# The products of the attention scores in four pieces, with the three passes of V's projection between them

## The chip, the cores and the metric

The kernel runs on one core of a Trainium2 chip. The metric is device microseconds of that core for one execution. TensorE (PE; its weight loads stand in rows of their own, PEld) multiplies out of on-chip memory into eight accumulator banks; VectorE (DVE) and ScalarE (ACT) read these banks, GpSimd (POOL) doesn't; SyncE (SP) issues the DMAs. Each engine works through its own list of instructions in order and waits on semaphores where it needs another's result.

## The reference, cut to what matters

```
xn = layernorm(X)                                  # X: 8 x 512 x 128
for i in range(6):                                 # the deep branch, width 128
    y = shift_tokens(x)                            # half of the channels come from the token before
    q, k, v = split(y @ Wqkv[i], 3)                # 16 heads of 64
    q, k = l2norm(q) * qs, l2norm(k) * ks          # then rotary, with tables
    # windows of 32 queries; each sees its own 32 keys and the 32 before
    sim = mask(8 * q @ k.T); out = softmax(sim) @ v
    x = out @ Wo[i] + x
    z = layernorm(shift_tokens(x)) * g + b
    a, gate = split(z @ W1[i] + b1, 2)             # 341 each
    x = (a * gelu(gate)) @ W2[i] + b2 + x
out = X + causal_attention(xn, Wq, Wk, Wv) + x
```

## The kernel before, in words

The time lies in the six layers of the deep branch: 6 layers x 8 batch entries = 48 bodies, each of 8 units, one after the other, written out by hand for each engine. A unit is 128 tokens and 8 of the 16 heads; `n` (0 to 7) is its place in the body. The work is a software pipeline: while unit u is projected, units before it are at later stages. The lags say how many units later a stage comes: V's projection `V_LAG` 2, the transposes of q and k and the scores `T_LAG` 7, the transposes of the softmax numerators `P_LAG` 9, the products with v and the transposes of their result 10, the output projection 12. The feed-forward part of the body before last is spread over certain `n`.

What TensorE does in a unit, in this order (`body` under `block.tensor`):

1. project q (line 464: three passes of 128x512, because each factor is split into a high and a low part), transpose q (line 471, four 128x128 blocks), project k, transpose k;
2. `attend` (line 510): for 8 heads and 4 windows a product on a part of the array, 64 rows by 32 columns;
3. at n = 3 the transposes for the layer norm, at even n the output projection (line 586), at n = 1, 3, 5 a chunk of the feed-forward (line 522), at n = 7 its down projection (line 549);
4. transpose the softmax numerators (line 471, `dsub`; called the p transposes here), project v (line 464 again), transpose the attention output (line 471, `o_sb`; the o transposes);
5. at n = 6 the layer norm's second transposes (`xt`), at n = 1, 3, 7 another chunk of the feed-forward (line 522);
6. `scores`: two products that write the window mask into the two score banks (line 483), then 32 small products (line 489), which the profile records as 64, since each float32 product is made in two.

Three accumulator banks (`T_BANK`) go round among everything that is transposed and V's projection. `T_USES` lists the uses of a body in order; use i takes bank i modulo 3, and `t_free` makes TensorE wait until the copy of the third use before has emptied it.

VectorE in a unit: a piece of the reciprocal square roots, the rotary product of q (line 923), sums of squares (line 932), then `o_sb` = attention output times reciprocal sum (line 1057), sums, the same for k, and at the end the maximum of the scores (line 1108) and their difference (line 1112), on which the next unit's `attend` waits. At n = 7 it adds the result of the down projection to the state (lines 1082 and 1083); the feed-forward chunk at the end of that unit waits for it.

ScalarE in a unit: exponential (line 729), copy and square of q (lines 703 and 706), copies of the transposed q and k (lines 738 and 746), copy of the transposed numerators (line 764), copy and square of k, copy of V (line 775), at even n the high part of x (line 684), copy of the transposed output (line 800), copies of feed-forward gates (line 718). At the end of n = 1 the Gelu (line 805), with a table load ahead of it and another one for the exponential behind it.

Of the kernel before, what the change touches and what calls it, by code (L numbers as in the profile page):

```python
# [43 lines left out]
TILES = SEQ // 128  # L44
UPB = 2 * TILES
BODIES = DEPTH * BATCH
NUNITS, NTILES = BODIES * UPB, BODIES * TILES
# [11 lines left out]
def build(nc, X, Wq, Wk, Wv, Wqkv, q_scale, k_scale, Wo, ln_g, ln_b, W1, b1, W2, b2,  # L59
          rot_tables, window_mask, causal_mask, eye, eye_bf, out):  # L60
    ctx = ExitStack()
    with ctx:
# [26 lines left out]
        xh = sb("xh", [128, SEQ], F32R)  # L89
# [82 lines left out]
        def wait(e, s, value):  # L172

            if value > 0:
                e.wait_ge(s, value)
# [5 lines left out]
        def live(i, total):  # L181
            return 0 <= i < total
# [43 lines left out]
        for n in range(UPB):  # L226
            T_USES += [("q", n), ("k", n)]
            if n == LN_AT:
                T_USES.append(("ln", n))
            T_USES += [("p", n), ("v", n), ("o", n)]  # L230
            if n == LNB_AT:
                T_USES.append(("lnb", n))
        T_LAGS = {"q": T_LAG, "k": T_LAG, "p": P_LAG, "v": V_LAG, "o": O_LAG}
        T_COPIED = {"q": cq, "k": ck, "p": cp, "v": v_copied, "o": co, "ln": clf, "lnb": clb}

        def t_bank(kind, n):
            return T_BANK[T_USES.index((kind, n)) % 3]
# [52 lines left out]
        def chunk(w, kind, h):  # L290
            return w[:, (2 * kind + h) * 512:(2 * kind + h) * 512 + 512]
# [142 lines left out]
        def _(pe):  # L434
# [12 lines left out]

            def project(g, b, layer, n, kind):

                lag = V_LAG if kind == 2 else 0  # L450
                u, h, t = unit(g, n, lag), half(n, lag), tslot(n, lag)
                bank = ps[:, t_bank("v", n) if kind == 2 else P_BANK[kind], :]
                if kind < 2:
                    if b == 0 and n < 2:
                        pe.wait_ge(wsplit_lo, layer * 6 + (2 * n + kind + 1))
                    wait(pe, rotated, 2 * u - 1 + kind)
                else:
                    if u % (UPB * BATCH) < 2:
                        pe.wait_ge(wsplit_lo, u // (UPB * BATCH) * 6 + 5 + h)
                    t_free(pe, g, "v", n)  # L460
                lhs = (xh[:, t * 128:t * 128 + 128], xh[:, t * 128:t * 128 + 128], xl[:, t * 128:t * 128 + 128])
                rhs = (chunk(wqkv_hi, kind, h), chunk(wqkv_lo, kind, h), chunk(wqkv_hi, kind, h))
                for i in range(3):
                    m = nc.tensor.matmul(bank, lhs[i], rhs[i], start=i == 0, stop=i == 2)  # L464
                m.then_inc(projected_v if kind == 2 else projected, 1)

            def transposes(g, kind, n, source, done):

# [2 lines left out]
                    m = nc.tensor.transpose(ps[:, t_bank(kind, n), i * 128:i * 128 + 128], source[:, i * 128:i * 128 + 128], ident[:, :])  # L471
                m.then_inc(done, 1)

            def scores(g, n):

                u, h, s = unit(g, n, T_LAG), half(n, T_LAG), slot(n, T_LAG, 2)
                wait(pe, cq, u + 1)
                wait(pe, ck, u + 1)
                wait(pe, o_copied, u - 2)
                wait(pe, subbed, u)  # L480
                first = 0 if tslot(n, T_LAG) == 0 else 1
                for par in range(2):
                    nc.tensor.matmul(ps[:, S_BANK + par, 0:256], ident_b[:, :], mask_w[:, first, :], start=True, stop=False, skip_group_check=True)
                kt, base = kT[:, h], tslot(n, T_LAG) % 2 * 128
                for hp in range(4):
                    for w in range(4):
                        for par in range(2):
                            rows = slice(64 * par, 64 * par + 64)
                            m = nc.tensor.matmul(ps[WIN * w:WIN * w + WIN, S_BANK + par, hp * 64:hp * 64 + 64],  # L489
                                                 qT[rows, s, hp, WIN * w:WIN * w + WIN], kt[rows, hp, base + WIN * w:base + WIN * w + 64],  # L490
                                                 start=False, stop=True, skip_group_check=True)
                m.then_inc(scored, 1)

            def attend(g, n):

# [56 lines left out]
            def body(g, b, layer):  # L552
                for n in range(UPB):
# [35 lines left out]
                    if live(unit(g, n, P_LAG), NUNITS):  # L589
                        wait(pe, expd, unit(g, n, P_LAG) + 1)  # L590
                        transposes(g, "p", n, dsub[:, slot(n, P_LAG, 2), :], tp)
                    if live(unit(g, n, V_LAG), NUNITS):
                        project(g, b, layer, n, 2)
                    if live(unit(g, n, O_LAG), NUNITS):
                        wait(pe, o_copied, unit(g, n, O_LAG) + 1)
                        transposes(g, "o", n, o_sb[:, :], to)
# [1 line left out]
                        wait(pe, xt_normed, g - 1)  # L598
                        transposes(g, "lnb", n, xt[:, :, :].rearrange("p t d -> p (t d)"), tlb)
                    feed_forward(g, b, layer, n, 1)  # L600
                    if live(unit(g, n, T_LAG), NUNITS):
                        scores(g, n)

            bodies(body)

# [60 lines left out]
        def _(act):  # L666
# [53 lines left out]
            def body(g, b, layer):  # L720
                for n in range(UPB):
# [42 lines left out]
                        nc.scalar.activation(pT[:, s, :, :].rearrange("p a b -> p (a b)"), ps[:, t_bank("p", n), :], ACT.Copy).then_inc(cp, 1)  # L764
                    if now:
                        square(g, n, 1)
                    if live(unit(g, n, V_LAG), NUNITS):
                        u, par = unit(g, n, V_LAG), half(n, V_LAG)
                        T = u // 2
                        act.wait_ge(projected_v, u + 1)  # L770
                        if par == 0:

                            wait(act, vw_ready[T % 2], (T // 2 - 1) * 128)
                            wait(act, vw_edge[1 - T % 2], (T // 2 - 1 + T % 2) * 32)
                        nc.scalar.activation(v_sb[:, T % TILES, par, :], ps[:, t_bank("v", n), :], ACT.Copy).then_inc(v_copied, 1)
                    if n % 2 == 0:
                        if n < UPB - 2 and now:
                            high_part(g, b, n // 2 + 1)
# [23 lines left out]
                    gate_copy(g, b, layer, n, 1)  # L802
                    if n == 1 and live(g - 3, BODIES):
                        act.wait_ge(gate_copied, (g - 2) * NFC)
                        nc.scalar.activation(gate[:, :, :].rearrange("p a b -> p (a b)"), gate[:, :, :].rearrange("p a b -> p (a b)"), ACT.Gelu).then_inc(gelu_done, 1)
# [473 lines left out]
```

## Time and profile before

| | |
|---|---|
| time, median of 3 runs | 3523.86 us (3520.87 to 3531.17) |
| the profiled execution | 3525.28 us, its span 3523.5 us |
| mean granted TensorE clock | 0.983 of full speed |
| busy shares of the span | PE 92%, PEld 72%, DVE 80%, ACT 75%, POOL 82% |

A busy share is an average over a pipeline in which the engines wait for each other in turn. Matmuls are pipelined and their recorded ends are modelled, so that the distance from start to start says more than a duration.

### The profile page before, as it was taken

To read this page: it belongs to the slowest core of one execution; us is meant where nothing else is said; L and a number is where in the kernel's file an instruction comes from. 1 tells how busy PE (TensorE), PEld (TensorE's weight loads), DVE (VectorE), ACT (ScalarE), POOL (GpSimd) and SP (SyncE) were. 2 spreads that over 40 slices of the span, in tenths; PEclk is the share of its full clock that TensorE was granted. 3 is DMA by queue.
4 is the path that set the end of the run, shared out by engine and by line. 5 is a ranking of instruction groups with operands and counts; after the bars stand their busy time and mean duration, and the time that the engine had idled before them with its cause. 6 is when DMAs were issued, how large, how long until landed. Compare 5 with 4: busy or idle time off the path is not lost.

```text
span 3523.5 us, 159255 instructions
## 1 busy us (share of the span) xinstructions
PE 3241.9 (92%) x64656; PEld 2539.0 (72%) x64656; DVE 2816.8 (80%) x6588; ACT 2640.4 (75%) x4953; POOL 2878.6 (82%) x2552
## 2 busy tenths in 40 slices
PE   3899999999998999999999999999999999999968
PEld 2677777777777777777777777777777777777735
DVE  7787888878788877888887788888788887887746
ACT  4687777777787778777877778787777777788635
POOL 4998888888888888898888889888888888898600
PEclk9999999999999999999999999999999999999989
DMA  3122322222232222232222222222232222222201
GB/s 88 51 63 67 82 74 60 71 65 63 79 80 52 78 66 63 73 83 58 75 65 64 70 78 70 55 72 63 66 81 75 62 69 64 64 74 63 70 18 39
DMA packets 170000, 235.44 MB, mean 67 GB/s; under 512 B 44486, under 2 KB 65476, under 8 KB 169284
## 3 DMA queue, kind: packets, MB, share of 16 engines
q1 hardware_dynamic: 169284, 225.30, 24.4%
q8 instruction: 521, 8.54, 1.0%
q14 instruction: 195, 1.60, 0.2%
HBM read 21.75 MB, written 2.10 MB: 7 GB/s over the span
## 4 chain that ended last, share of the span: by engine, by line
PE 54%; DVE 19%; issue 14%; ACT 11%; POOL 2%; ACTq 0%; DVEq 0%; DMA 0%; POOLq 0%
PE ps L464 12%; PE ps L471 11%; PE ps L586 8%; PE ps L510 7%; PE ps L549 4%; PE ps L489 4%; PE ps L522 4%; DVE t L923 3%; DVE smax L1108 3%; ACT qk L703 3%; DVE roots L949 2%; DVE dsub L1112 2%; DVE gate L1014 2%; ACT L729 2%; DVE bst L878 1%
## 5 line engine op out<-in xcount | busy, mean ns | idle before, releaser
L1196 POOL TENSOR_TENSOR qk<-qk,rot 128x512 f32<-128x512 f32 x768 | 989.5, 1288 | 135.1 <-DVE t L923 131.5
L1199 POOL TENSOR_TENSOR qk<-qk,t 128x512 f32<-128x512 f32 x768 | 985.6, 1283 | 69.3 <-DVE t L923 9.5
L923 DVE TENSOR_TENSOR t<-ps,rot 128x512 f32<-128x512 f32 x768 | 527.6, 687 | 392.7 <-ACT qk L703 382.3
L1209 POOL TENSOR_TENSOR qk<-qk,roots 128x512 f32<-128x512 f32 x768 | 791.8, 1052 | 6.6 <-DVE roots L995 6.6
L764 ACT ACTIVATE pT<-ps 128x512 f32<-128x512 f32 x384 | 229.9, 599 | 549.6 <-PE ps L471 549.6
L464 PE MATMUL ps<-wqkv_hi,xh 128*128 128x512 f32 x1152 | 567.7, 493 | 59.9 <-ACT qT L738 44.3
L932 DVE TENSOR_REDUCE roots<-sq 128x8 f32<-128x512 f32 x768 | 521.7, 679 | 0.0
L706 ACT ACTIVATE sq<-qk 128x512 f32<-128x512 f32 x768 | 485.1, 632 | 24.4
L703 ACT ACTIVATE qk<-ps 128x512 f32<-128x512 f32 x768 | 456.7, 595 | 61.6 <-PE ps L464 61.5
L471 PE MATMUL ps<-ident,qk 128*128 128x128 f32 x3072 | 462.7, 274 | 14.8 <-POOL qk L1209 11.9
L471 PEld LDWEIGHTS ps<-ident,qk 128*128 128x128 f32 x3072 | 380.1, 141 | 129.6 <-POOL qk L1209 16.6
L464 PE MATMUL ps<-wqkv_lo,xh 128*128 128x512 f32 x1152 | 460.1, 399 | 0.0
L464 PE MATMUL ps<-wqkv_hi,xl 128*128 128x512 f32 x1152 | 459.9, 399 | 0.0
L510 PE MATMUL ps<-vw,pT 64*32 64x64 f32 x24576 | 332.0, 225 | 87.8 <-DVE dsub L1112 70.5
L586 PE MATMUL ps<-oT,wo_sb 128*128 128x128 f32 x3072 | 393.8, 281 | 0.9 <-ACT gate L718 0.9
L510 PEld LDWEIGHTS ps<-vw,pT 64*32 64x32 f32 x24576 | 274.2, 106 | 161.1 <-issue 160.8
L586 PEld LDWEIGHTS ps<-oT,wo_sb 128*128 128x128 f32 x3072 | 357.4, 191 | 18.9 <-issue 1.5
L489 PE MATMUL ps<-kT,qT 64*32 64x64 f32 x24576 | 334.0, 225 | 0.2 <-issue 0.2
L489 PEld LDWEIGHTS ps<-kT,qT 64*32 64x32 f32 x24576 | 271.0, 106 | 82.6 <-issue 82.4
L464 PEld LDWEIGHTS ps<-wqkv_hi,xh 128*128 128x128 f32 x1152 | 219.9, 191 | 111.9 <-ACT qT L738 48.5
L949 DVE TENSOR_REDUCE roots<-roots 128x75 f32<-128x150 f32 (+1 forms) x980 | 290.5, 296 | 1.2 <-DVE roots L884 0.2
L1057 DVE TENSOR_TENSOR o_sb<-ps,rinv 128x512 f32<-128x512 f32 x384 | 262.4, 683 | 33.8 <-PE ps L510 32.3
(117 smaller groups left out, 6027.5 us busy)
## 6 DMA issues: line engine op xcount, KB each, us to landing
vw<-v_sb SPq DMA_DIRECT2D x1152, 128.0 KB
vw<-v_sb SPq DMA_DIRECT2D x768, 64.0 KB, 2.1
wqkv_raw<-L_ffn_Wqkv SPq DMA_DIRECT2D x36, 256.0 KB, 3.4
qk<-L_attn_X SPq DMA_DIRECT2D x16, 256.0 KB, 2.8
wo_sb<-L_ffn_Wo SPq DMA_DIRECT2D x6, 512.0 KB, 4.2
out<-t SPq DMA_DIRECT2D x8, 256.0 KB, 2.3
w_raw<-L_ffn_W SPq DMA_DIRECT2D x6, 341.0 KB, 3.1
w_sb<-L_ffn_W SPq DMA_DIRECT2D x12, 57.0 KB
```

The lines of the kernel that those rows point to most:

```text
L464: m = nc.tensor.matmul(bank, lhs[i], rhs[i], start=i == 0, stop=i == 2)
L471: m = nc.tensor.transpose(ps[:, t_bank(kind, n), i * 128:i * 128 + 128], source[:, i * 128:i * 128 + 128], ident[:, :])
L489: m = nc.tensor.matmul(ps[WIN * w:WIN * w + WIN, S_BANK + par, hp * 64:hp * 64 + 64], qT[rows, s, hp, WIN * w:WIN * w + WIN], kt[rows, hp, ...
L510: m = nc.tensor.matmul(ps[WIN * w:WIN * w + WIN, S_BANK + par, 256 + hp * 64:320 + hp * 64], pT[rows, s, hp, WIN * w:WIN * w + WIN], vw[ro ...
L586: m = nc.tensor.matmul(W1B[:, 0:128], wo_sb[:, c, :], oT[:, s, c, :], start=c == 0, stop=c == 7)
L703: nc.scalar.activation(y, ps[:, P_BANK[kind], :], ACT.Copy).then_inc(qk_copied, 1)
L706: nc.scalar.activation(sq[:, kind, :], y, ACT.Square).then_inc(squared, 1)
L923: nc.vector.tensor_tensor(t2[:, s, kind, :].rearrange("p (h a d) -> p h a d", a=2, d=DH // 2), x, sin, ALU.mult).then_inc(rotated, 1)
L932: nc.vector.tensor_reduce(n2[:, n // GROUP, col:col + 8], view_v(sq[:, kind, :]), AX.X, ALU.add).then_inc(reduced, 1)
L1196: nc.gpsimd.tensor_tensor(x, x, cos, ALU.mult).then_inc(cos_done, 1)
L1199: nc.gpsimd.tensor_tensor(y, y, t2[:, s, kind, :], ALU.add).then_inc(summed, 1)
L1209: nc.gpsimd.tensor_tensor(x, x, r, ALU.mult).then_inc(normed, 1)
```

## The change

On TensorE the three passes of V's projection leave their place between the p transposes and the o transposes. The 32 small products of the scores are cut into four pieces of eight (one pair of heads each), and a pass of V's projection stands behind each of the first three pieces. The banks' order follows: in `T_USES` V comes last in its unit. On ScalarE the copy of V, which stood ahead of the copy of the transposed output, is now the last thing of its unit (at n = 1 still ahead of the Gelu). No instruction is added or removed, and VectorE, GpSimd and the DMA queues keep their lists.

```
-            T_USES += [("p", n), ("v", n), ("o", n)]
+            T_USES += [("p", n), ("o", n)]
             if n == LNB_AT:
                 T_USES.append(("lnb", n))
+            T_USES.append(("v", n))
...
+            def v_pass(n, i):
+
+                h, t = half(n, V_LAG), tslot(n, V_LAG)
+                x, w = (xl if i == 2 else xh), (wqkv_lo if i == 1 else wqkv_hi)
+                m = nc.tensor.matmul(ps[:, t_bank("v", n), :], x[:, t * 128:t * 128 + 128], chunk(w, 2, h), start=i == 0, stop=i == 2)
+                if i == 2:
+                    m.then_inc(projected_v, 1)
...
-                    if live(unit(g, n, V_LAG), NUNITS):
-                        project(g, b, layer, n, 2)
                     if live(unit(g, n, O_LAG), NUNITS):
                         wait(pe, o_copied, unit(g, n, O_LAG) + 1)
                         transposes(g, "o", n, o_sb[:, :], to)
...
-                    if live(unit(g, n, T_LAG), NUNITS):
-                        scores(g, n)
+                    has_scores, has_v = live(unit(g, n, T_LAG), NUNITS), live(unit(g, n, V_LAG), NUNITS)
+                    if has_scores:
+                        wait_for_scores(g, n)
+                        masks(n)
+                    if has_v:
+                        wait_for_v(g, n)
+                    for i in range(4):
+                        if has_scores:
+                            score_pair(n, i)
+                        if has_v and i < 3:
+                            v_pass(n, i)
```

TensorE in the unit n = 5, from the p transposes to the first pass of the next unit, before (what stands in brackets is what the instruction waits for):

```order
L471 MATMUL ps<-ident,dsub 128x128 [waits copied_o,expd]
L471 MATMUL ps<-ident,dsub 128x128 x3
L464 MATMUL ps<-wqkv_hi,xh 128x512 [waits copied_q]
L464 MATMUL ps<-wqkv_lo,xh 128x512
L464 MATMUL ps<-wqkv_hi,xl 128x512
L471 MATMUL ps<-ident,o_sb 128x128 [waits copied_k,o_copied]
L471 MATMUL ps<-ident,o_sb 128x128 x3
L483 MATMUL ps<-mask_w,ident_b 128x256 [waits o_copied,subbed,copied_k,copied_q]
L483 MATMUL ps<-mask_w,ident_b 128x256
L489 MATMUL ps<-kT,qT 32x64 x32
L464 MATMUL ps<-wqkv_hi,xh 128x512 [waits rotated,xl_ready]
```

The same place now (line 504 is the scores, 472 V's passes, 458 the projections of q and k):

```order
L480 MATMUL ps<-ident,dsub 128x128 [waits v_copied,expd]
L480 MATMUL ps<-ident,dsub 128x128 x3
L480 MATMUL ps<-ident,o_sb 128x128 [waits copied_q,o_copied]
L480 MATMUL ps<-ident,o_sb 128x128 x3
L495 MATMUL ps<-mask_w,ident_b 128x256 [waits o_copied,subbed,copied_k,copied_q]
L495 MATMUL ps<-mask_w,ident_b 128x256
L504 MATMUL ps<-kT,qT 32x64 [waits copied_k]
L504 MATMUL ps<-kT,qT 32x64 x7
L472 MATMUL ps<-wqkv_hi,xh 128x512
L504 MATMUL ps<-kT,qT 32x64 x8
L472 MATMUL ps<-wqkv_lo,xh 128x512
L504 MATMUL ps<-kT,qT 32x64 x8
```

The o transposes now follow the p transposes directly, and where the array once went from the masks to the small products and on to the next unit, it goes to and fro three times more.

ScalarE at the end of the unit n = 1 and the start of n = 2, before:

```order
L764 ACTIVATE pT<-ps 128x512 [waits attended,transposed_p]
L703 ACTIVATE qk<-ps 128x512 [waits transposed_k,projected]
L706 ACTIVATE sq<-qk 128x512 [waits reduced,qk_copied]
L775 ACTIVATE v_sb<-ps 128x512 [waits projected_v]
L800 ACTIVATE oT<-ps 128x512 [waits transposed_o]
L718 ACTIVATE gate<-ps,b_sb 113x512 [waits gate_done]
L805 ACT_TABLE_LOAD
L805 ACTIVATE gate<-gate 114x1536 [waits gate_copied]
```

The same place now (825 is the copy of V, 828 the Gelu):

```order
L787 ACTIVATE pT<-ps 128x512 [waits attended,transposed_p]
L726 ACTIVATE qk<-ps 128x512 [waits transposed_k,projected]
L729 ACTIVATE sq<-qk 128x512 [waits reduced,qk_copied]
L814 ACTIVATE oT<-ps 128x512 [waits transposed_o]
L741 ACTIVATE gate<-ps,b_sb 113x512 [waits gate_done]
L825 ACTIVATE v_sb<-ps 128x512 [waits projected_v]
L828 ACT_TABLE_LOAD
L828 ACTIVATE gate<-gate 114x1536 [waits gate_copied]
```

The copy of V went behind the copies of the output and of the gate, right ahead of the table load.

## Rows read from the trace of the kernel before

**Rows 1.** The page: busy time, share of the span, instructions.
```profile
PE 3241.9 (92%) x64656; PEld 2539.0 (72%) x64656; DVE 2816.8 (80%) x6588; ACT 2640.4 (75%) x4953; POOL 2878.6 (82%) x2552
```

**Rows 2.** One body by busy time: length, then each engine's busy us; PEclk.
```profile
1701.52:1768.18 66.66, 64.25 (x1343) 51.08 (x1337) 54.90 (x125) 53.07 (x100) 59.41 (x53) 1.00 0.28 74
```

**Rows 3.** TensorE's waits in that body: total us, times, longest.
```profile
PE ps L510 <- DVE dsub L1112: 1.1, 2, 0.8
PE ps L464 <- ACT qT L738: 1.0, 1, 1.0
```

**Rows 4.** TensorE's timeline, end of n = 5: start, us, what [idle before].
```profile
1705.71 0.60 PE L471 MATMUL ps<-ident,dsub 128*128 128x128 f32 x4
1706.07 0.48 PE L464 MATMUL ps<-wqkv_hi,xh 128*128 128x512 f32 x1
...
1706.84 0.60 PE L471 MATMUL ps<-ident,o_sb 128*128 128x128 f32 x4
1707.28 0.38 PE L483 MATMUL ps<-mask_w,ident_b 128*128 128x256 bf16 x2
1707.59 0.86 PE L489 MATMUL ps<-kT,qT 64*32 64x64 f32 x64
1708.38 0.50 PE L464 MATMUL ps<-wqkv_hi,xh 128*128 128x512 f32 x1
1708.72 0.40 PE L464 MATMUL ps<-wqkv_lo,xh 128*128 128x512 f32 x1
```

**Rows 5.** TensorE's timeline of 0.135 us from a first score (n = 4).
```profile
1700.53 0.27 PE L483 MATMUL ps<-mask_w,ident_b 128*128 128x256 bf16 x1
1700.73 0.34 PE L489 MATMUL ps<-kT,qT 64*32 64x64 f32 x16
```

**Rows 6.** TensorE's weight loads behind the scores of n = 5.
```profile
1708.38 0.19 PEld L464 LDWEIGHTS ps<-wqkv_hi,xh 128*128 128x128 f32 x1
```

**Rows 7.** The whole program's waits of the weight loads.
```profile
PEld ps L489 <- issue: 82.4, 386, 0.4
```

**Rows 8.** TensorE's timeline, n = 6: transposes that follow transposes.
```profile
1715.08 0.60 PE L471 MATMUL ps<-ident,o_sb 128*128 128x128 f32 x4
1715.52 0.60 PE L471 MATMUL ps<-ident,xt 128*128 128x128 f32 x4
```

**Rows 9.** VectorE's timeline: o_sb of n = 5.
```profile
1705.75 0.68 DVE L1057 TENSOR_TENSOR o_sb<-ps,rinv 128x512 f32<-128x512 f32 x1
```

**Rows 10.** TensorE's timeline at n = 7.
```profile
1724.14 0.60 PE L471 MATMUL ps<-ident,o_sb 128*128 128x128 f32 x4
1724.82 0.46 PE L522 MATMUL ps<-xn_hi,w_hi 128*114 128x512 f32 x1
```

**Rows 11.** VectorE's timeline at n = 7.
```profile
1723.96 0.76 DVE L1083 SCALAR_TENSOR_TENSOR xs<-ps,b_sb,xs 64x512 f32<-64x512 f32 x1
```

**Rows 12.** ScalarE's timeline, end of n = 1 and start of n = 2.
```profile
1741.17 0.58 ACT L775 ACTIVATE v_sb<-ps 128x512 f32<-128x512 f32 x1
1741.65 0.59 ACT L800 ACTIVATE oT<-ps 128x512 f32<-128x512 f32 x1
...
1742.83 1.28 ACT L805 ACT_TABLE_LOAD   x1
1744.12 1.48 ACT L805 ACTIVATE gate<-gate 114x1536 f32<-114x1536 f32 x1
```

**Rows 13.** VectorE's timeline at n = 2.
```profile
1748.07 0.69 DVE L923 TENSOR_TENSOR t<-ps,rot 128x512 f32<-128x512 f32 x1 [4.16 <-ACT qk L703]
...
1749.33 0.68 DVE L1057 TENSOR_TENSOR o_sb<-ps,rinv 128x512 f32<-128x512 f32 x1
```

**Rows 14.** TensorE's timeline, masks of n = 1; o transposes of n = 2, start of n = 3.
```profile
1741.02 0.39 PE L483 MATMUL ps<-mask_w,ident_b 128*128 128x256 bf16 x2
...
1750.07 0.66 PE L471 MATMUL ps<-ident,o_sb 128*128 128x128 f32 x4
...
1751.66 0.50 PE L464 MATMUL ps<-wqkv_hi,xh 128*128 128x512 f32 x1
```

More of the change, by code:

```diff
@@ L448, in project @@
             def project(g, b, layer, n, kind):
[L450 to L460, printed above, removed]
+                u, h, t = unit(g, n, 0), half(n, 0), tslot(n, 0)
+                if b == 0 and n < 2:
+                    pe.wait_ge(wsplit_lo, layer * 6 + (2 * n + kind + 1))
+                wait(pe, rotated, 2 * u - 1 + kind)
                 lhs = (xh[:, t * 128:t * 128 + 128], xh[:, t * 128:t * 128 + 128], xl[:, t * 128:t * 128 + 128])
@@ L463, in project, with wait_for_v @@
                 for i in range(3):
-                    m = nc.tensor.matmul(bank, lhs[i], rhs[i], start=i == 0, stop=i == 2)
-                m.then_inc(projected_v if kind == 2 else projected, 1)
+                    m = nc.tensor.matmul(ps[:, P_BANK[kind], :], lhs[i], rhs[i], start=i == 0, stop=i == 2)
+                m.then_inc(projected, 1)
+            def wait_for_v(g, n):
+                u, h = unit(g, n, V_LAG), half(n, V_LAG)
+                if u % (UPB * BATCH) < 2:
+                    pe.wait_ge(wsplit_lo, u // (UPB * BATCH) * 6 + 5 + h)
+                t_free(pe, g, "v", n)
+            def v_pass(n, i):
[4 more added lines that the diff above has]
+                    m.then_inc(projected_v, 1)
             def transposes(g, kind, n, source, done):
@@ L472, in transposes, with wait_for_scores @@
                 m.then_inc(done, 1)
-            def scores(g, n):
-                u, h, s = unit(g, n, T_LAG), half(n, T_LAG), slot(n, T_LAG, 2)
+            def wait_for_scores(g, n):
+                u = unit(g, n, T_LAG)
                 wait(pe, cq, u + 1)
@@ L480, in scores, with masks @@
                 wait(pe, subbed, u)
+            def masks(n):
                 first = 0 if tslot(n, T_LAG) == 0 else 1
@@ L483, in scores, with score_pair @@
                     nc.tensor.matmul(ps[:, S_BANK + par, 0:256], ident_b[:, :], mask_w[:, first, :], start=True, stop=False, skip_group_check=True)
+            def score_pair(n, hp):
+                h, s = half(n, T_LAG), slot(n, T_LAG, 2)
                 kt, base = kT[:, h], tslot(n, T_LAG) % 2 * 128
[L485 to L492, printed above, removed]
+                for w in range(4):
+                    for par in range(2):
+                        rows = slice(64 * par, 64 * par + 64)
+                        m = nc.tensor.matmul(ps[WIN * w:WIN * w + WIN, S_BANK + par, hp * 64:hp * 64 + 64],
+                                             qT[rows, s, hp, WIN * w:WIN * w + WIN], kt[rows, hp, base + WIN * w:base + WIN * w + 64],
+                                             start=False, stop=True, skip_group_check=True)
+                if hp == 3:
+                    m.then_inc(scored, 1)
             def attend(g, n):
@@ L766, in body @@
                         square(g, n, 1)
[L767 to L775, printed above, removed]
                     if n % 2 == 0:
@@ L802, in body @@
                     gate_copy(g, b, layer, n, 1)
+                    if live(unit(g, n, V_LAG), NUNITS):
+                        u, par = unit(g, n, V_LAG), half(n, V_LAG)
+                        T = u // 2
+                        act.wait_ge(projected_v, u + 1)
+                        if par == 0:
+                            wait(act, vw_ready[T % 2], (T // 2 - 1) * 128)
+                            wait(act, vw_edge[1 - T % 2], (T // 2 - 1 + T % 2) * 32)
+                        nc.scalar.activation(v_sb[:, T % TILES, par, :], ps[:, t_bank("v", n), :], ACT.Copy).then_inc(v_copied, 1)
                     if n == 1 and live(g - 3, BODIES):
```

## The prediction, as put on record

> **What bounds the kernel now.** I read the page's busy shares first [rows 1]: TensorE is busy 92% of the span, no other engine over 82%. Then one whole body by the windows view [rows 2]: 66.66 us for 8 units, TensorE 64.25 of it, the next busiest (GpSimd) 59.41, and the granted clock 1.00, which is the upper of the two levels, 2.4 GHz. So TensorE's own list of work sets the time, and little else. The waits of TensorE in that body [rows 3] say where it doesn't: 1.1 us in two waits of `attend` for VectorE's difference of the scores, and 1.0 us at n = 2, where V's projection waits for ScalarE's copy of q. A body is therefore some 64 us of TensorE's list and some 2 us of waits, and what lengthens the list lengthens the time, except where a wait takes it in.
>
> **What the interleaved block costs TensorE.** Durations are distances from start to start, since recorded ends are modelled.
>
> Before. The scores take 0.79 us from their first product to the next unit's first weight load (1707.59 to 1708.38) [rows 4]. V's three passes cost 1.13 us less 0.44: the p transposes start at 1705.71 and the o transposes at 1706.84 [rows 4], and four transposes that are followed directly by others take 0.44 (1715.08 to 1715.52) [rows 8]. That is 0.69. Together 1.48 us a unit.
>
> After, three things recur. (a) A piece of 16 recorded products: from the start of the first to the recorded end of the sixteenth 0.34 us [rows 5]. At the end of the whole burst the next load starts 0.07 before the last recorded end (0.86 less 0.79) [rows 4], so a piece takes 0.27 up to the load behind it. (b) Into the full array: the load and the first pass take 0.34 until the second pass can start (1708.38 to 1708.72) [rows 4]. The load isn't hidden there: it starts together with its pass, at 1708.38 [rows 6], behind the burst and not beside it. (c) Out of the full array: the second mask starts at 1700.53, the first score at 1700.73, 0.20 later [rows 5], though a mask product takes only 0.11 behind another (two are recorded as 0.38 long [rows 4], one as 0.27 [rows 5]). So 0.09 us passes with nothing streaming. This isn't one unit's accident: the weight loads of the scores stand idle 82.4 us in 386 waits, 0.21 each, for nothing that the profile shows [rows 7].
>
> The block is 4 x 0.27 + 3 x (0.34 + 0.09) = 2.37 us against 1.48: **0.89 us more in each unit**.
>
> The Trainium skill, page "TensorEngine Tiling (Array Packing)", section "Tiling Modes", says that going from one tiling of the array to another empties TensorE first. It speaks against this change, which makes six more such crossings a unit. The trace agrees at both kinds of crossing (0.09 us with nothing streaming after the masks, an unhidden load after the scores). Without that rule the same instructions would cost no more than the 1.48 us of now.
>
> No row shows a piece by itself, or a pass between two pieces. Bounds: a piece is at least a quarter of the burst, 0.79 / 4 = 0.20, and a pass at least 0.34, so that the block is 1.82 and a unit 0.34 dearer. At most a piece takes the 0.34 of its records [rows 5], and a pass 0.50 (if the 0.09 comes on both sides, with rounding), block 2.86, 1.38 dearer. I take 0.89, since both crossings in it are read from the same kinds of neighbours.
>
> **What moves with it, in a body of 8 units.**
>
> - Waits of `attend` that go. The difference of the scores comes at the end of a chain from the p transposes over ScalarE and VectorE; with the scores' block longer, TensorE asks for it 0.89 later. The 1.1 us in two waits [rows 3] goes whole: -1.1.
> - A wait that grows at n = 7. The feed-forward chunk waits for VectorE's addition to the state: that ends at 1724.72 (1723.96 + 0.76) [rows 11] and the chunk starts at 1724.82, 0.68 after the o transposes began, not 0.44 [rows 10]. V's three passes were work under that wait. Gone from there, all their 0.69 is waited: +0.7.
> - The o transposes lose the same cover. At n = 5 `o_sb` ends at 1706.43 (1705.75 + 0.68) [rows 9]; right behind the p transposes they could start at 1706.15 (1705.71 + 0.44). That is a wait between 0 and 0.3 us, smaller where TensorE arrives later by the `attend` wait that went: +0.2.
> - n = 1 and n = 2 together. There ScalarE leads: Gelu and two table loads, then q's copy, for which VectorE stood idle 4.16 us before its rotary product and then made `o_sb`, ending at 1750.01 [rows 13]; the o transposes start at 1750.07 and the next unit at 1751.66, 1.59 later [rows 14]. Behind this `o_sb` the block is 2.37 instead of 0.79, so +1.58. And ScalarE's chain itself starts later. Without V's copy (0.48, 1741.17 to 1741.65) it would reach the table load at 1742.35 instead of 1742.83 [rows 12]; now the copy of V stands there, and V's last pass is done only at 1741.02 - 0.69 + 0.31 + 3 x 0.70 = 1742.74, or up to 0.3 later with a wait of the o transposes [rows 14]. With 0.58 for the copy the table load moves to 1743.3 to 1743.6, +0.5 to +0.8; I take 0.6. Behind it queue the Gelu and everything of n = 2. For the pair: +2.2 (without the interplay it would be 1.8).
> - The six other units pay 0.89 each: +5.3.
> - Elsewhere ScalarE's late copy costs nothing: its next tasks need the next unit's projection, which ends after the copy. No DMA changes its list; V's windows are needed eight units later.
>
> The sum is 5.3 - 1.1 + 0.7 + 0.2 + 2.2 = **7.3 us a body**, for 48 bodies 350 us. The changes of layer, where TensorE waits for split weights, take in perhaps a unit or two of it at five places, an estimate of -10 us. Against the profiled execution's 3525 us (the median of the runs is 3524, so no correction), the forecast is 3525 + 350 - 10, some **3865 us**, 9.7% more.
>
> **The rivals.**
>
> 1. *The waits take in more.* The block costs 0.89, but nothing new waits, and n = 2's 1.0 us [rows 3] is used up as well: 8 x 0.89 - 1.1 - 1.0 = 5.0 a body, 240 in all, 3765 us. For it: later stages of TensorE give the other engines time. Against it: the addition at n = 7 follows TensorE's own down projection, and at n = 2 ScalarE's chain starts behind V's last pass.
> 2. *The crossings are cheaper*, at the low bound of 0.34: six units 2.0, n = 1 and 2 (block 1.82: 1.03, plus 0.3) 1.3, -0.7 of `attend`'s waits, +0.7 and +0.3: 3.6 a body, 3700 us. The skill's page "TensorE: Matmul & The Clock Gate", Part 2, has the engine's queue pull weight loads ahead of matmuls under way, which would hide V's loads behind the pieces. Against it stands the load at 1708.38 [rows 6], which was not pulled ahead of the scores.
> 3. *Faster.* The passes stream while a piece's loads and drains run, so that the block takes no more than the scores' 0.79. Then n = 0, 3 and 6 gain 0.69 each, n = 1 some 0.3; the units that wait for others gain nothing: -2.4 a body, 3410 us. It decides once the block is under some 1.3 us, as the new waits cost 1.2 a body by themselves. Against it: the idle 0.21 before every burst [rows 7].
> 4. *Dearer.* The block at its upper bound: six units 8.3, n = 1 and 2 some 3.1, -1.1 and +0.9: 11.2 a body, 4060 us.
>
> **How the numbers follow.** My forecast (3790 to 3930) has 0.54, rival 1 0.19, rival 2 0.11, rival 3 0.04, rival 4 0.10, and no change 0.02 (moves that cancel, which no row supports). The range of 3690 to 3960 holds the forecast, rival 1 and most of rival 2. Within 0.3% is about what a measurement of this kernel can tell from no change: faster 0.05, same 0.02, slower 0.93.
>
> **What would show it.** After the change a unit's timeline should read 0.27 from a piece's start to V's load, 0.43 from there to the next piece, some 2.4 from the first score to the next unit's projection; `attend` no longer waiting for the difference; the chunk at n = 7 waiting some 0.9 us more than four transposes take; the o transposes of n = 2 waiting for `o_sb`, and the table load behind V's copy. The forecast is wrong if V's loads start beside the pieces, or if the `attend` waits remain.

## The result and the profile after

The changed kernel takes 3895.97 us (median of 4 runs, 3893.0 to 3897.15) against 3522.77 us (3520.87 to 3531.17) for the kernel before: a ratio of 1.1053 with an interval of 1.1034 to 1.1072, or 10.5% slower. The forecast was 3865 us in a range of 3690 to 3960. The profiled execution has a span of 3893.8 us and a mean granted clock of 0.966; before these were 3523.5 and 0.983.

The page of the kernel after: busy us (share of the span) and instructions, and the granted clock of TensorE in 40 slices.

```profile
PE 3630.2 (93%) x64649; PEld 2599.5 (67%) x64656; DVE 2820.4 (72%) x6588; ACT 2695.4 (69%) x4953; POOL 2877.8 (74%) x2552
...
PEclk9999999999999999999999999999999999999979
```

VectorE and GpSimd are busy for as many microseconds as before [rows 1], within 4, and ScalarE for 55 more, while TensorE's busy time has grown by 388 us without an instruction added. The added time is TensorE's.

Two bodies of the kernel after by the windows view, the first from n = 5 to n = 5 and the second from n = 0 to n = 0, and seven microseconds out of the second (bounds, length, then each engine's busy us with its instructions, PEclk, DMA share, GB/s):

```profile
1884.90:1958.77 73.87, 71.20 (x1340) 51.61 (x1338) 55.03 (x125) 54.18 (x100) 59.46 (x54) 1.00 0.25 67
2063.90:2140.70 76.80, 74.12 (x1343) 53.29 (x1337) 55.02 (x124) 54.30 (x100) 59.38 (x54) 0.96 0.23 60
2090.00:2097.00 7.00, 7.00 (x63) 4.44 (x64) 3.99 (x7) 3.71 (x8) 5.93 (x7) 0.51 0.01 4
```

So there are two kinds of body. In the first the clock is at its upper level throughout, and a body takes 73.87 us where it took 66.66 [rows 2]. The second is 2.9 us longer: for some 7 us TensorE had about half of its clock. Of the 42 bodies in the middle of the program (the fifth to the 46th), 26 have such a stretch. Before, 13 of the 42 had one (72 us at the lower level in all, against 205 now), all of them bodies that are some 4 to 9 us longer than the rest anyway. "Undisturbed" below is a body with neither; distances in it are medians over all such bodies (23 before, 16 after), and their lengths are 66.63 and 73.87 us.

TensorE's timeline at n = 5 of the first of these bodies (start, us, what):

```profile
1887.79 0.60 PE L480 MATMUL ps<-ident,dsub 128*128 128x128 f32 x4
1888.22 0.60 PE L480 MATMUL ps<-ident,o_sb 128*128 128x128 f32 x4
1888.66 0.38 PE L495 MATMUL ps<-mask_w,ident_b 128*128 128x256 bf16 x2
1888.97 0.34 PE L504 MATMUL ps<-kT,qT 64*32 64x64 f32 x16
1889.25 0.49 PE L472 MATMUL ps<-wqkv_hi,xh 128*128 128x512 f32 x1
1889.67 0.34 PE L504 MATMUL ps<-kT,qT 64*32 64x64 f32 x16
1889.94 0.50 PE L472 MATMUL ps<-wqkv_lo,xh 128*128 128x512 f32 x1
...
1891.08 0.34 PE L504 MATMUL ps<-kT,qT 64*32 64x64 f32 x16
1891.35 0.50 PE L458 MATMUL ps<-wqkv_hi,xh 128*128 128x512 f32 x1
```

Read the distances of the starts: a piece takes 0.27 to 0.28 us up to V's pass (1888.97 to 1889.25), a pass 0.42 to 0.43 up to the next piece (1889.25 to 1889.67), and from the first score to the next unit's projection it is 2.38 us, where the scores whole took 0.79 [rows 4]. The o transposes start 0.43 after the p transposes: they wait for nothing here. The weight load of V's first pass starts with its pass, behind the piece and not beside it:

```profile
1889.24 0.19 PEld L472 LDWEIGHTS ps<-wqkv_hi,xh 128*128 128x128 f32 x1
```

The program's waits (total us, times, longest), TensorE's weight loads ahead of the scores first:

```profile
PEld ps L504 <- issue: 376.8, 1520, 0.4
...
PE ps L480 <- DVE o_sb L1080: 95.7, 57, 2.6
...
PE ps L526 <- DVE dsub L1135: 14.5, 15, 1.8
```

The idle time ahead of a burst of scores was 82.4 us in 386 waits [rows 7]; now there are four bursts a unit, and it is 376.8 us in 1520 waits, 0.25 each. `attend`'s wait for the difference of the scores has gone from the ordinary bodies (15 cases in the program; before there were two in each body [rows 3]). A wait of the o transposes for `o_sb` has come, once in each body.

That wait stands at n = 2. ScalarE's timeline at the end of n = 1 of the same body, then TensorE's at n = 2 (in brackets idle time before, and what ended it):

```profile
1925.31 0.59 ACT L787 ACTIVATE pT<-ps 128x512 f32<-128x512 f32 x1
...
1927.43 0.68 ACT L741 ACTIVATE gate<-ps,b_sb 113x512 f32<-113x512 f32 x1
1928.80 0.60 ACT L825 ACTIVATE v_sb<-ps 128x512 f32<-128x512 f32 x1 [0.69 <-PE ps L472]
1929.41 1.28 ACT L828 ACT_TABLE_LOAD   x1
```

```profile
1934.19 0.66 PE L480 MATMUL ps<-ident,dsub 128*128 128x128 f32 x4
1936.65 0.66 PE L480 MATMUL ps<-ident,o_sb 128*128 128x128 f32 x4 [1.81 <-DVE o_sb L1080]
```

ScalarE stands still for 0.69 us for V's last pass, copies V, and only then loads the table for the Gelu: 4.10 us after the copy of the numerators began (1925.31 to 1929.41), where it was 3.30 before (from this row to the table load at 1742.83 in [rows 12]).

```profile
1739.53 0.59 ACT L764 ACTIVATE pT<-ps 128x512 f32<-128x512 f32 x1
```

All of n = 2 is later by that, and the o transposes start 2.46 us after the p transposes, 2.03 more than where they wait for nothing.

TensorE at n = 7:

```profile
1906.88 0.60 PE L480 MATMUL ps<-ident,o_sb 128*128 128x128 f32 x4
1908.25 0.46 PE L538 MATMUL ps<-xn_hi,w_hi 128*114 128x512 f32 x1 [0.78 <-issue]
```

The feed-forward chunk starts 1.37 us after the o transposes, 0.68 before [rows 10]. The profile names no releaser, but VectorE's addition to the state answers: it ended at 1908.15 (this row of VectorE's timeline, with line 1083 of before in [rows 11]), and the chunk began 0.1 later.

```profile
1907.39 0.76 DVE L1106 SCALAR_TENSOR_TENSOR xs<-ps,b_sb,xs 64x512 f32<-64x512 f32 x1
```

At n = 3 the same happened on a smaller scale, at a place that the prediction did not name. TensorE, then VectorE:

```profile
1944.72 0.60 PE L480 MATMUL ps<-ident,o_sb 128*128 128x128 f32 x4
1945.40 0.46 PE L538 MATMUL ps<-xn_hi,w_hi 128*114 128x512 f32 x1
```

```profile
1944.55 0.75 DVE L1037 SCALAR_TENSOR_TENSOR gate<-ps,b_sb,gate 114x512 f32<-114x512 f32 x1 [0.66 <-PE ps L538]
```

The second chunk waits until VectorE has emptied the bank of the first one: 1944.55 + 0.75 = 1945.30, and the chunk starts at 1945.40, 0.68 after the o transposes. Before it was 0.36 (1757.24 to 1757.60); V's passes had been work under this wait too.

```profile
1757.24 0.60 PE L471 MATMUL ps<-ident,o_sb 128*128 128x128 f32 x4
1757.60 0.47 PE L522 MATMUL ps<-xn_hi,w_hi 128*114 128x512 f32 x1
```

Put together from undisturbed bodies, unit by unit (from the projection of q of one unit to that of the next; us):

| n | 0 | 1 | 2 | 3 | 4 | 5 | 6 | 7 | body |
|---|---|---|---|---|---|---|---|---|---|
| before | 7.82 | 7.54 | 9.54 | 7.85 | 8.66 | 6.86 | 8.66 | 9.65 | 66.63 |
| after | 8.72 | 8.52 | 10.87 | 9.04 | 8.72 | 7.62 | 9.15 | 11.23 | 73.87 |

n = 0 has nothing but the block and pays 0.90. n = 4, 5 and 6 pay less because `attend` no longer waits there (-0.83, -0.14, -0.41), n = 7 and n = 3 pay more for the two chunks (+0.7, +0.3), and n = 1 and 2 together pay 2.31.

### The profile page after: what moved, and what is told of

It reads as the page before. It is cut to its first block, busy times and chain, and to the rows that moved or that the text cites. A ratio compares the mean times of both kernels' runs of the same rounds, so it can differ in the third digit from the quotient of the medians.

```text
span 3893.8 us, 159248 instructions
## 1 busy us (share of the span) xinstructions
PE 3630.2 (93%) x64649; PEld 2599.5 (67%) x64656; DVE 2820.4 (72%) x6588; ACT 2695.4 (69%) x4953; POOL 2877.8 (74%) x2552
## 4 chain that ended last, share of the span: by engine, by line
PE 81%; issue 6%; ACT 6%; DVE 5%; POOL 1%; DMA 0%; DVEq 0%; ACTq 0%; POOLq 0%
PE ps L480 17%; PE ps L458 14%; PE ps L472 13%; PE ps L504 10%; PE ps L602 7%; PE ps L526 7%; PE ps L538 6%; PE ps L565 4%; PE ps L495 2%; ACT L752 2%; ACT L828 2%; DVE o_sb L1080 1%; DVE t L946 1%; ACT qk L726 1%; ACT dsub L752 1%
## 5 line engine op out<-in xcount | busy, mean ns | idle before, releaser
L504 PE MATMUL ps<-kT,qT 64*32 64x64 f32 x24576 | 537.2, 234 | 0.0
L504 PEld LDWEIGHTS ps<-kT,qT 64*32 64x32 f32 x24576 | 282.8, 107 | 377.1 <-issue 376.8
L480 PE MATMUL ps<-ident,qk 128*128 128x128 f32 x3072 | 475.4, 279 | 6.9 <-POOL qk L1232 5.5
L480 PEld LDWEIGHTS ps<-ident,qk 128*128 128x128 f32 x3072 | 395.7, 144 | 122.5 <-issue 12.7
L1131 DVE TENSOR_REDUCE smax<-ps 128x8 f32<-128x512 f32 x384 | 262.4, 683 | 275.5 <-PE ps L504 275.1
L825 ACT ACTIVATE v_sb<-ps 128x512 f32<-128x512 f32 x384 | 229.2, 597 | 331.9 <-PE ps L472 331.9
L458 PE MATMUL ps<-wqkv_hi,xh 128*128 128x512 f32 x768 | 396.5, 516 | 14.1 <-POOL xl L1209 9.7
L1209 POOL TENSOR_TENSOR xl<-xs,xh 128x128 fp32r<-128x128 f32 x192 | 84.0, 437 | 359.0 <-ACT xh L707 358.9
L480 PE MATMUL ps<-ident,o_sb 128*128 128x128 f32 x1536 | 234.8, 276 | 95.7 <-DVE o_sb L1080 95.7
```

Source lines behind the costliest of these rows:

```text
L458: m = nc.tensor.matmul(ps[:, P_BANK[kind], :], lhs[i], rhs[i], start=i == 0, stop=i == 2)
```

## The experiments

Nine kernels were run. The theory after the result was: the crossings between the full array and the small products cost some 7 us a body, and a lower clock behind the longer wait at n = 2 costs the rest. The rivals were that the order of the waits, and not the crossings, makes the time, and that the lower clock comes from the pieces themselves.

### Scores whole, V's passes behind them (e1)

```
                     for i in range(4):
                         if has_scores:
                             score_pair(n, i)
-                        if has_v and i < 3:
+                    for i in range(3):
+                        if has_v:
                             v_pass(n, i)
```

> The changed kernel with the scores uncut again: masks, all 32 products, then V's three passes, then the next unit. V stays at the end of the unit on both engines; the array crosses as often as before the change. If the crossings are the cost (0.89 us of the 7.2 us that a body grows, in each unit), what is left is the lost cover alone: n = 7 and n = 3 wait 0.7 and 0.25 us more ahead of a feed-forward chunk, n = 1 and 2 lose some 1 us, and the waits of attend at n = 4 and 6 come back: a body of 68.5 to 69.5 us, 3610 to 3660 us in all. If V's new place and its late copy are the cost and the cutting is cheap, it stays above 3800 us.

Measured: 3640.39 us (3637.65 to 3642.63), ratio to before 1.0324 (1.0307 to 1.0341). All waits, copies and banks stand as in the change; the three round trips are gone, V's passes stand behind the last score, and with that go 256 of the 373 us. An undisturbed body takes 69.37 us: +2.74 over before for what was moved, and the three round trips add 4.50 to that. The round trips by themselves are 0.9 a unit, 7.1 a body; the difference is waits that e1 still has (`attend` at n = 4 0.58 us beyond its own pace, the p transposes at n = 2 0.55, the o transposes at n = 1 and 5 some 0.3 each, the q transposes at n = 7 0.64 for their bank) and that the longer block takes in. The 4.50 make 216 us by 48 bodies; the remaining 40 fit the clock, whose lower level the 42 bodies show for 106 us in all here and for 205 in the change.

### Two pieces instead of four (e2)

```
-                        if has_v and i < 3:
-                            v_pass(n, i)
+                        if has_v and i == 1:
+                            for j in range(3):
+                                v_pass(n, j)
```

> The changed kernel with the scores in two pieces of 16 products and all three passes of V between them: one crossing to and fro more than before, where the changed kernel has three. By the crossings: a piece of two 0.38, three passes between tilings 0.90, block 1.66 us against 2.37 in four pieces and 1.48 uncut, so 0.2 us a unit over the uncut kernel and 0.7 us under the changed one: 3670 to 3720 us. If the number of crossings does not matter, the same time as the uncut kernel within 10 us, or as the changed one.

Measured: 3636.28 us (3628.28 to 3637.06), ratio 1.0313 (1.0296 to 1.033), so no more than e1. The block at n = 0 of one body, from TensorE's timeline:

```profile
1927.60 0.46 PE L504 MATMUL ps<-kT,qT 64*32 64x64 f32 x32
1927.98 0.51 PE L472 MATMUL ps<-wqkv_hi,xh 128*128 128x512 f32 x1
1928.33 0.40 PE L472 MATMUL ps<-wqkv_lo,xh 128*128 128x512 f32 x1
1928.56 0.39 PE L472 MATMUL ps<-wqkv_hi,xl 128*128 128x512 f32 x1
1928.89 0.45 PE L504 MATMUL ps<-kT,qT 64*32 64x64 f32 x32
```

A half takes 0.38, three passes 0.91 up to the second half. With another 0.38 this block is 1.67 us, some 0.18 more than whole scores and whole projection, as the crossings say. But the time did not follow: in undisturbed bodies n = 0, 3 and 6 pay 0.15 to 0.17 each against e1, n = 2 is some 0.4 shorter, and the other units stay within 0.06. The expectation missed because it let every unit pay: at n = 1, 4, 5 and 7 the first round trip fits under the waits that e1 still had. At n = 2 the p transposes waited for ScalarE's exponential in e1 (24.2 us in 46 waits over the program) and hardly do here (4.8 us in 6); V's last pass stands ahead of the second half of the scores, so that ScalarE gets V sooner. The second and third round trips find less to fit under: from e2 to the change, n = 0, 2, 3 and 6 pay 0.7 to 0.8 each, n = 1 0.63, and n = 4, 5 and 7 0.2 to 0.4.

### The late copy of V alone, in the kernel before (e3)

```
-                    if live(unit(g, n, V_LAG), NUNITS):
-                        ...
-                        nc.scalar.activation(v_sb[:, T % TILES, par, :], ps[:, t_bank("v", n), :], ACT.Copy).then_inc(v_copied, 1)
...
                     gate_copy(g, b, layer, n, 1)
+                    if live(unit(g, n, V_LAG), NUNITS):
+                        ...
+                        nc.scalar.activation(v_sb[:, T % TILES, par, :], ps[:, t_bank("v", n), :], ACT.Copy).then_inc(v_copied, 1)
```

> The kernel before with one part of the change alone: ScalarE's copy of V at the end of its unit, TensorE as before. If the copy costs only where it has to wait for a late V, nothing here: V is projected long before, 3515 to 3535 us. If the copy's place itself costs (the bank that k's transposes wait for comes free later, the exponential starts later), 3570 us or more.

Measured: 3576.53 us (3575.56 to 3579.12), ratio 1.0142 (1.0125 to 1.0159). The expectation missed: by itself the late copy is not free. An undisturbed body takes 68.52 us, +1.89, at two places. At n = 7 (+1.11) the q transposes need the bank in which V of n = 6 lies. ScalarE's row, then TensorE's:

```profile
1951.56 0.59 ACT L802 ACTIVATE v_sb<-ps 128x512 f32<-128x512 f32 x1
```

```profile
1952.30 0.63 PE L471 MATMUL ps<-ident,qk 128*128 128x128 f32 x4 [0.95 <-ACT v_sb L802]
```

At n = 4 (+0.75) `attend` waits longer for the difference of the scores, because a tiny instruction of VectorE in front of the reductions takes 0.92 us. VectorE's row, then the row of GpSimd beside it:

```profile
1927.05 0.92 DVE L884 TENSOR_TENSOR roots<-roots,mv 128x4 f32<-128x4 f32 x1
```

```profile
1926.66 1.29 POOL L1199 TENSOR_TENSOR qk<-qk,t 128x512 f32<-128x512 f32 x1
```

It ends at 1927.97, and GpSimd's instruction, which had begun earlier, at 1927.95. Over the program (line, count | busy, mean ns), e3 and then the kernel before:

```profile
L884 DVE TENSOR_TENSOR roots<-roots,mv 128x4 f32<-128x4 f32 x48 | 40.0, 832 | 1.7
```

```profile
L884 DVE TENSOR_TENSOR roots<-roots,mv 128x4 f32<-128x4 f32 x48 | 8.7, 182 | 1.6
```

Before, it started ahead of that GpSimd instruction and took 0.17. In the changed kernel neither place shows (the same instruction has a mean of 228 ns there, and V is the last of its unit's bank uses), so it pays neither of these two prices.

### The late copy everywhere but at n = 6 (e9)

The edit is that of e3, with `n == 6` left at the old place of the copy.

> The kernel with ScalarE's late copy alone, which was 50 us slower than the kernel before, with the copy back in its old place at n = 6 only. If the 1.1 us at n = 7 are the bank that q's transposes share with the V of n = 6, copied late behind the layer norm's copies, they go: 1.1 us a body, 3520 to 3530 us if nothing else was wrong, and some 3562 us if the 0.75 us at n = 4, where a VectorE instruction of 128x4 takes 0.9 instead of 0.2 us beside GpSimd, are of another cause and stay. If the late copy costs by itself, 3575 us again.

Measured: 3555.71 us (3553.37 to 3558.59), ratio 1.0102 (1.0084 to 1.0121). The wait at n = 7 is gone (9.65 us again), the one at n = 4 stays (9.40 instead of 8.66), and an undisturbed body is 67.37, +0.74, of which 48 make 36 us: what was measured. So the two prices of e3 are separate in the ordinary body. The time did not follow for n = 7: the undisturbed bodies of e3 and e9 differ by 1.15 us, which by 48 would be 55 us, and the ratios differ by 0.004, or 14 us. In e3 the other bodies lengthen the mean by less (1.25 us over the undisturbed body, 1.88 here). The lower clock level has a part in that (41 us of the 42 bodies in e3, 61 here); what else does, the runs do not say.

### Work put under the wait at n = 2 (e4)

```
+                        if n == 2:
+                            t_free(pe, g, "p", n)
+                            for i in range(12):
+                                nc.tensor.matmul(ps[:, t_bank("p", n), 0:256], ident_b[:, :], mask_w[:, 1, :], start=True, stop=True)
                         wait(pe, expd, unit(g, n, P_LAG) + 1)
                         transposes(g, "p", n, dsub[:, slot(n, P_LAG, 2), :], tp)
```

Twelve products that nobody reads are added to the changed kernel.

> The changed kernel plus twelve products of 256 columns that nobody reads, at n = 2 ahead of the p transposes, 1.3 us of TensorE inside the wait of 2 us for o_sb that stands there. The changed kernel's clock falls to the lower level for 6.8 us at n = 2 and n = 3 of 26 of 42 bodies, and such a body is 76.7 us instead of 73.9. If the long wait at n = 2 lets the clock fall, the added work makes the program faster: bodies of 73.9 throughout, the low stretches down to those at the changes of layer, 3835 to 3870 us. If the many crossings let it fall, or the wait is already the shorter part of it, no change or some 10 us more: 3885 to 3910 us.

Measured: 3816.73 us (3813.36 to 3822.17), ratio 1.0829 (1.0811 to 1.0847), mean clock 0.991. With more work on its busiest engine the program is 79 us shorter than the changed kernel, rather more than was expected. TensorE at n = 2, and the windows view of one body:

```profile
2045.26 1.47 PE L609 MATMUL ps<-mask_w,ident_b 128*128 128x256 bf16 x12
2046.57 0.60 PE L480 MATMUL ps<-ident,dsub 128*128 128x128 f32 x4
2047.81 0.65 PE L480 MATMUL ps<-ident,o_sb 128*128 128x128 f32 x4 [0.64 <-DVE o_sb L1084]
```

```profile
2022.77:2096.58 73.81, 72.31 (x1364) 52.74 (x1359) 54.99 (x124) 54.20 (x100) 59.38 (x54) 1.00 0.25 64
```

The body is as long as an undisturbed one of the changed kernel, so the added products lie wholly under the wait. What went is the lower clock: one of the 42 bodies has it instead of 26. It is therefore not the pieces that bring it: these are all here, and e1, which has none, shows the lower level in 27 bodies.

### The copy of V behind the Gelu at n = 1 (e6)

```
                     gate_copy(g, b, layer, n, 1)
+                    if n == 1 and live(g - 3, BODIES):
+                        act.wait_ge(gate_copied, (g - 2) * NFC)
+                        ... ACT.Gelu).then_inc(gelu_done, 1)
                     if live(unit(g, n, V_LAG), NUNITS):
...
-                    if n == 1 and live(g - 3, BODIES):
-                        act.wait_ge(gate_copied, (g - 2) * NFC)
-                        ... ACT.Gelu).then_inc(gelu_done, 1)
```

> The changed kernel with ScalarE's copy of V at n = 1 behind the Gelu, not ahead of it, so that the table load no longer waits for V's last pass. If ScalarE's chain is what TensorE waits for at n = 2, the Gelu starts 1.3 us earlier, the exponential 0.7, and the wait for o_sb at n = 2 goes from 2.0 to some 1.3 us: 0.7 us a body, 3855 to 3870 us, and down to 3780 if the shorter wait also keeps the clock up. If the chain starts elsewhere, 3885 to 3900 us.

Measured: 3783.53 us (3781.88 to 3784.35), ratio 1.0732 (1.0715 to 1.0748), mean clock 0.987. That is 112 us less than the change. The undisturbed body is 73.03 (-0.84, nearly all of it at n = 2: 10.08 instead of 10.87, the wait beyond four transposes 1.30 instead of 2.03), which makes 40 us; the remaining 72 are the clock, since only 4 of the 42 bodies show the lower one. Two different edits that shorten the same wait thus take the same loss away.

### The old order at n = 7 alone (e7)

```
+                    if n == 7 and live(unit(g, n, V_LAG), NUNITS):
+                        wait_for_v(g, n)
+                        for i in range(3):
+                            v_pass(n, i)
                     if live(unit(g, n, O_LAG), NUNITS):
```

(with `T_USES` in the old order at n = 7, and no passes between the pieces there)

> The changed kernel with the old order at n = 7 alone: scores uncut, V's passes whole between the p and the o transposes. If V's place there covered the wait for the addition to the state, this unit gives back 0.70 for the cover and 0.89 for the crossings, 1.6 us a body: 3810 to 3830 us. If it covered nothing, the crossings alone, 0.9 us a body: 3845 to 3860 us.

Measured: 3822.41 us (3818.2 to 3832.52), ratio 1.0852 (1.0833 to 1.0872), mean clock 0.966 as in the change. n = 7 takes 9.67 us instead of 11.23, the other units are unchanged: 0.70 for the cover under the addition to the state and 0.90 for the round trips, by 48 some 75 us, and 74 came.

### V's projection ahead of `attend` at n = 4 and 6 (e5)

```
+        V_EARLY = (4, 6)
...
+                    if n in V_EARLY and live(unit(g, n, V_LAG), NUNITS):
+                        project(g, b, layer, n, 2)
                     if live(unit(g, n, A_LAG), NUNITS):
                         attend(g, n)
```

(in the kernel before, whole scores; `T_USES` has V first at these n)

> The kernel before with V's three passes moved whole, at n = 4 and n = 6 alone, from behind the p transposes to ahead of attend, where TensorE waits 0.83 and 0.41 us for the difference of the scores in every undisturbed body; scores uncut, ScalarE as before. If V's place matters by what it covers, the passes (0.69) fill these waits and the o transposes, whose o_sb is ready early there, take no new wait: some 1.1 us a body, 3465 to 3480 us, under both kernels. If VectorE and ScalarE only shift along with TensorE and the wait returns elsewhere, 3515 to 3530 us.

Measured: 3583.27 us (3576.37 to 3586.51), ratio 1.0157 (1.0141 to 1.0174). n = 4 gains the 0.70 that was expected, and n = 5 loses it again, as its `attend` now waits. n = 6 loses 1.8, since the layer norm's transposes need the bank in which V lies, and the copy of V comes too late for them:

```profile
1815.08 0.60 PE L472 MATMUL ps<-ident,o_sb 128*128 128x128 f32 x4
1817.66 0.63 PE L472 MATMUL ps<-ident,xt 128*128 128x128 f32 x4 [1.98 <-ACT v_sb L778]
```

So the expectation missed at both n: cover for one wait was cover taken from another.

### The output projection ahead of `attend` at n = 4 (e8)

```
+                    if n == 4 and live(tile_of(g, n), NTILES):
+                        ...
+                            m = nc.tensor.matmul(W1B[:, 0:128], wo_sb[:, c, :], oT[:, s, c, :], start=c == 0, stop=c == 7)
                     if live(unit(g, n, A_LAG), NUNITS):
                         attend(g, n)
...
-                    if n % 2 == 0 and live(tile_of(g, n), NTILES):
+                    if n % 2 == 0 and n != 4 and live(tile_of(g, n), NTILES):
```

(in the kernel before)

> The kernel before with the output projection at n = 4 ahead of attend instead of behind it, nothing else. V moved ahead of attend only shifted the wait by one unit, because the chain from the p transposes of one unit to attend of the next runs over ScalarE and VectorE and TensorE's 1.89 us between attend and the next p transposes are part of the loop. If so, the output projection fills the wait of 0.83 us, the p transposes come 0.8 us earlier, and the o transposes take some 0.3 us of it back: 3495 to 3510 us. If the wait comes back whole elsewhere: 3518 to 3535 us.

Measured: 3496.48 us (3490.36 to 3499.26), ratio 0.9928 (0.9913 to 0.9943): faster than both kernels, by 0.7% than before. TensorE at n = 4:

```profile
1751.38 0.60 PE L471 MATMUL ps<-ident,qk 128*128 128x128 f32 x4
1751.82 1.95 PE L580 MATMUL ps<-oT,wo_sb 128*128 128x128 f32 x16
1753.70 0.86 PE L510 MATMUL ps<-vw,pT 64*32 64x64 f32 x64
1754.49 0.66 PE L471 MATMUL ps<-ident,dsub 128*128 128x128 f32 x4
```

`attend` starts behind 1.9 us of the output projection and waits for nothing: n = 4 takes 7.78 us instead of 8.66, n = 5 0.31 more, the body 66.07 instead of 66.63. The wait that the change took away at n = 4 by a longer block is had here with work that stood behind it anyway.

## Why the prediction was right, and where it was not

**The price of the block: right.** 0.27 a piece and 0.43 a pass were measured, as worked out, and 0.90 a unit against 0.89. The rival with cheaper crossings falls: V's loads do not start beside the pieces. (By its own terms the upper bound for a pass is 0.34 + 2 x 0.09 = 0.52 and not 0.50, which changes nothing in the forecast.) The pair of e1 and the change prices three round trips a unit at 256 us, 216 of them in undisturbed bodies. The Trainium skill's page "TensorEngine Tiling (Array Packing)", section "Tiling Modes", says that a change of tiling empties TensorE first. The trace agrees: the weight loads stand idle 0.25 us ahead of a burst of scores, in 1520 waits.

**The waits of `attend`: right in kind, small in size.** They went whole, and gave 1.48 us a body instead of 1.1. The forecast counted the two that the view of waits lists [rows 3], which come to 1.24 by the distances of the starts; another 0.24 lay in n = 5 and n = 1.

**n = 7: right.** +0.7 was forecast and measured (the chunk starts 1.37 us after the o transposes where it was 0.68), and e7 gives it back.

**n = 1 and 2: right.** +2.31 for the pair, forecast 2.2. The table load came 0.80 later, the end of the 0.5 to 0.8 worked out rather than the 0.6 taken.

**The o transposes of n = 5: wrong.** +0.2 was forecast and nothing came; VectorE was early enough. Why is open: in e2 `attend` doesn't wait at n = 5 either, and the o transposes there start 0.74 after the p transposes, where 0.43 was measured in the change. And **n = 3 was not seen**: +0.3 for the chunk there, the same loss of cover as at n = 7. The 0.44 that the prediction reads as the pace holds only for transposes followed by transposes; ahead of a chunk it is 0.36. With what `attend` gave beyond the forecast, these misses nearly cancel, so that a body without disturbance came out at +7.24 against 7.3.

**The changes of layer and other longer bodies: mis-sized.** The forecast let them take in 10 us. In the 42 bodies the mean lies above the undisturbed body by 2.05 us before and by 0.84 in e4, where the lower clock is nearly absent: 1.21 less, 58 us by 48 bodies. Part of that is the clock too, as 13 of the longer bodies of before had a stretch at the lower level.

**The clock: missed.** The prediction reads 1.00 in one body [rows 2] and lets it stand for all. TensorE waits longer at n = 2: before, V's first pass came 1.63 us after the p transposes started, 1.27 more than where it waits for nothing; now the o transposes wait 2.03. In 26 of the 42 bodies the granted clock falls to its lower level, 1.2 GHz, for some 7 us, and in 25 of these such a stretch begins within n = 2. The rows from the body at 2063.90:

```profile
2088.80 0.66 PE L480 MATMUL ps<-ident,o_sb 128*128 128x128 f32 x4 [1.81 <-DVE o_sb L1080]
...
2090.44 0.47 PE L504 MATMUL ps<-kT,qT 64*32 64x64 f32 x16
2090.84 0.79 PE L472 MATMUL ps<-wqkv_lo,xh 128*128 128x512 f32 x1
2091.56 0.47 PE L504 MATMUL ps<-kT,qT 64*32 64x64 f32 x16
```

Pieces take 0.40 instead of 0.27 there, passes 0.72 instead of 0.43. By e4 this costs 79 us.

So the total, 31 us from the forecast, owes something to luck: 347 us for the body's length (forecast 350) less 58 (forecast 10) plus 79 (forecast nothing) is 368, and the spans differ by 370. The mechanism inside the ordinary body was right; the two terms outside it were each off by 50 to 80 us with opposite signs.

**One sentence was wrong by itself:** that ScalarE's late copy of V costs nothing elsewhere. In the changed kernel neither of e3's two places appears, but in the old order of the banks the late copy costs 1.4% (e3).

## What to carry to other kernels

Cutting a burst of small products to lay big ones between them costs a round trip each time, here 0.18 us for one (e2) and 0.90 for three, and can pay only where a wait longer than that is filled; count the crossings first. Work between two transposes can be cover for a wait that the profile does not show because it is covered: before moving it, look for what ends late on the other engines at that place in every unit, not only in those with a wait. And where TensorE is nearly always busy, a wait that grows by less than a microsecond can cost more in granted clock than in itself (72 us against 40 in e6): look at the clock of many bodies, not of one.

## What was not expected of the hardware

- The granted clock fell behind a wait of 2.03 us beyond the transposes at n = 2 in 26 of 42 bodies of the changed kernel, and seldom where the same wait was filled (e4) or shortened to 1.30 (e6). The Trainium skill's page "TensorE: Matmul & The Clock Gate", section "A second HAM failure mode: psum-queue depth-cycling", tells of a kernel whose short idle times between groups of matmuls made the clock swing between its levels; the traces here show such a swing behind one wait in a body. e1 and e2 have the same wait (2.03 and 1.99) and showed the lower level in 27 and 21 of the 42 bodies, but for less time (106 and 72 us in all, against 205 in the change), so that this wait alone does not settle how much is lost. What else decides is open.
- A VectorE instruction of 128x4 elements took 0.83 us on average instead of 0.18 (e3) when GpSimd had begun a long instruction ahead of it (0.39 us ahead in the rows shown). The Trainium skill's page "SBUF — State Buffer", section "SBUF: two separate sides", has VectorE and GpSimd share a pair of ports that one of them holds for a whole instruction, if VectorE reads two operands from that memory; this instruction reads two, and it ended within 0.03 us of GpSimd's in 46 of 48 cases.
